# Layer 3 of a four-layer graph network: the edge network as a program of its own with longer lags, and a pipelined node network

**Trace summary.** One profiled execution on the slowest core, in us unless ns is written; L12 is line 12 of the kernel. 1 busy time (PEld: TensorE's weight loads), 2 busy tenths in 40 slices (PEclk: granted clock), 3 DMA queues, 4 the chain that ended last, 5 costly groups with the idle time before them and its releaser, 6 DMA issues. The chain is left out here.

```text
span 16790.4 us, 304093 instructions
## 1 busy us (share of the span) xinstructions
PE 8731.3 (52%) x49436; PEld 7500.6 (45%) x49437; DVE 10725.7 (64%) x42546; ACT 4897.3 (29%) x17581; POOL 8398.0 (50%) x8728
## 2 busy tenths in 40 slices
PE   1000000777777444444774677777777775333334
PEld 1000000777777344444663566666666664333333
DVE  9999993777777633333663577777777777444442
ACT  0022222555555211111001355555555553000001
POOL 0277777666666377777000233333333331777772
PEclk9999999888888555555895788888888886555555
DMA  0000000111111211111330111111111112211112
GB/s 15 13 15 15 15 15 16 30 29 29 29 29 29 26 35 35 35 35 32 87 84 18 30 29 29 29 29 29 29 29 29 29 29 26 32 27 27 27 27 23
DMA packets 1531767, 492.36 MB, mean 29 GB/s; under 512 B 1300175, under 2 KB 1419783, under 8 KB 1531375
## 3 DMA queue, kind: packets, MB, share of 16 engines
q0 software_dynamic: 279040, 306.31, 8.8%
q1 hardware_dynamic: 1252334, 182.62, 7.3%
HBM read 393.01 MB, written 98.20 MB: 29 GB/s over the span
## 5 line engine op out<-in xcount | busy, mean ns | idle before, releaser
L586 POOL DMA_INDIRECT rows<-a_dram,win x1760 | 1660.6, 944 | 4403.9 <-DMA win<-recd_dram 3973.9
L529 POOL DMA_INDIRECT recd_dram<-rec,pos_st x1680 | 1678.7, 999 | 1207.2 <-ACT pos_st L452 693.6
L586 POOL DMA_INDIRECT rows<-xl_dram,win x1760 | 1678.1, 953 | 986.5 <-DMA win<-recd_dram 502.2
L847 POOL DMA_INDIRECT recs_dram<-rows,place x1760 | 1711.4, 972 | 713.2 <-issue 525.6
L1001 POOL DMA_INDIRECT rows<-h_dram,win x1760 | 1668.4, 948 | 780.8 <-issue 534.9
L656 PE MATMUL bank<-identb,shared 128*128 128x128 bf16 x3520 | 370.3, 233 | 3008.7 <-DVE shared L753 3007.5
L1014 PE MATMUL bank<-rows,ph 128*128 128x64 f32 x3520 | 853.1, 424 | 1531.6 <-DMA rows<-h_dram,win 1531.6
L656 PEld LDWEIGHTS bank<-identb,shared 128*128 128x128 bf16 x3520 | 263.2, 104 | 3042.3 <-issue 3032.4
L623 ACT ACTIVATE ph<-eh,nme 128x128 f32<-128x128 f32 x3520 | 1124.8, 390 | 1412.4 <-DVE nme L791 1406.9
L1014 PEld LDWEIGHTS bank<-rows,ph 128*128 128x128 f32 x3520 | 783.4, 327 | 1601.3 <-issue 1601.3
L600 ACT ACTIVATE eh<-shared,e 128x128 f32<-128x128 bf16 x3520 | 1123.8, 389 | 734.2 <-DVE e L1171 722.3
(11 more groups left out here) (245 smaller groups left out, 22028.8 us busy)
## 6 DMA issues: line engine op xcount, KB each, us to landing
win<-recd_dram SPq DMA_DIRECT2D x5280, 10.5 KB
shared<-recs_dram SPq DMA_DIRECT2D x520, 134.0 KB, 2.1
rows<-xl_dram,win POOLq DMA_INDIRECT x1760
recs_dram<-rows,place POOLq DMA_INDIRECT x1760
rows<-a_dram,win POOLq DMA_INDIRECT x1760
win<-recs_dram SPq DMA_DIRECT2D x1760, 1.5 KB
rows<-h_dram,win POOLq DMA_INDIRECT x1760
recd_dram<-rec,pos_st POOLq DMA_INDIRECT x1680
```

What stands on the lines that cost most here:

```text
L529: pool.indirect_dma_start(k.recd_dram, bass.IndirectOffsetOnAxis(ap=k.pos_st[:, half, c:c + 1].bitcast(U32), axis=0), k.rec[:, half, c, :] ...
L586: pool.indirect_dma_start(k.rows[:, g.at, i, columns], None, table, bass.IndirectOffsetOnAxis(ap=k.win[:, g.at, i, 0:1].bitcast(U32), axis ...
L847: pool.indirect_dma_start(k.recs_dram, bass.IndirectOffsetOnAxis(ap=k.place[:, g.at, i:i + 1].bitcast(U32), axis=0), k.rows[:, g.at, i, 0: ...
```

**Old kernel.**

| what | before |
|---|---|
| time, median of 3 runs | 16780.21 us (16768.79 to 16780.47) |
| profiled execution: its time, its span | 16792.17 us, 16790.4 us |
| busy over the span: VectorE, TensorE, GpSimd, ScalarE | 64%, 52%, 50%, 29% |
| edge network of layer 3, 10000 to 12000 us: granted TensorE clock | about 0.81 |
| node network, 9000 to 9300 us: granted TensorE clock | 0.50 |

**Reference program.**

```python
x = concatenate([nodes[snd], nodes[rcv], edg], -1)        # 64 + 64 + 16
q = x @ Wq + bq
h = layer_norm(relu(x @ W0 + b0), g0, beta0)
h = layer_norm(relu(h @ W1 + b1), g1, beta1)
logits = relu(h @ Wf + bf)
e = exp(logits - segment_max(logits, rcv)[rcv])
w = e / segment_sum(e, rcv)[rcv]
out = leaky_relu(segment_sum(q * w, rcv))
```

**Modification.** Layer 3 gets its own function, `mlp_edges`, with ten groups per loop body, lags 0 to 9, and buffers of ten. ReLU moves into the copies behind the transposes, since an inverse deviation is positive and the bias is then one per partition; `t` becomes one multiplication by the broadcast inverse deviation. Mask building and weighted sums, interleaved before, are separate stages. A deviation's variance is taken ahead of other VectorE work, and its Newton steps follow later in the turn, now for two groups three apart. The product bank of the first layer is doubled, the second layer's dot column is copied out by ScalarE. `mlp_nodes` is written out as a pipeline with lags 0 to 7. The other layers keep their order.

```diff
+R2 = 10
+def mlp_pipelined(eng, z, stages):
+    in_turns(eng, z.NG, z.NG, lambda at: 2 * z.NIT if at < R else 0, stages, R2)
+def unrolled(count, stages):
+    for t in range(count + max(lag for lags, _ in stages for lag in lags)):
+        for lags, what in stages:
+            groups = [Group(t - lag, t - lag, (t - lag) % R, 0) if 0 <= t - lag < count else None for lag in lags]
+            if any(groups):
+                what(*groups)
...
-    a.activation(k.hT[:, norm], k.bank[(4, 6)[norm]][:, 0:G // 2 * P], ACT.Copy).then_inc(s.hT_done[norm], 1)
+def mlp_copy0(a, k, m):
...
+    a.activation(k.hT[:, 0], turned_p(k, 0), ACT.Relu).then_inc(s.hT_done[0], 1)
+def mlp_copy1(a, k, m):
...
+    a.activation(k.hT[:, 1], turned_p(k, 1), ACT.Relu, bias=k.w1b[:]).then_inc(s.hT_done[1], 1)
...
+class Deviations:
+    def variances(self, v, g0, g1):
...
+        v.tensor_scalar(k.var[:], k.ss[:], 1.0 / D, EPS_MLP, ALU.mult, ALU.add).then_inc(s.var_done, 1)
+    def inverses(self, v, g0, g1):
...
+        link(v.tensor_scalar(rr.bitcast(I32), var.bitcast(I32), 1, None, ALU.logical_shift_right))
+        link(v.tensor_scalar(r.bitcast(I32), rr.bitcast(I32), -1.0, float(0x5F3759DF), ALU.mult, ALU.add))
+        for _ in range(3):
+            link(v.tensor_tensor(rr, r, r, ALU.mult))
+            link(v.scalar_tensor_tensor(rr, rr, -0.5, var, ALU.mult, ALU.mult))
+            link(v.scalar_tensor_tensor(r, rr, 1.5, r, ALU.add, ALU.mult))
...
-    for g in range(G):
-        last = v.scalar_tensor_tensor(k.t1[:, g, :], k.bank[5][:, g * P:g * P + D], k.rstd[:, 0, g:g + 1], k.w1b[:],
-                                      ALU.mult, ALU.add)
+    v.tensor_tensor(k.t1[:], k.bank[5 + two].rearrange("p (g d) -> p g d", g=G)[:, :, 0:D], over_features(k.rstd[:, 0]),
+                    ALU.mult).then_inc(s.t_done, 1)
...
+    a.activation(k.dots[:, two], second_p(k)[:, :, D], ACT.Copy)
+    a.activation(k.sq1[:, two], second_p(k)[:, :, 0:D], ACT.Square).then_inc(s.sq_done[1], 1)
...
+def mlp_edges(nc, z, k):
...
+            def load_windows(g):
+                after(sp, s.negT_done, g.c - R2 + 1)
+                after(sp, s.gathered[g.at], loaded(g) - 16 * G)
...
+            def gather(g):
+                after(pool, s.s_done, g.c - R2 + 1, alone=True)
+                after(pool, s.win_loaded[g.at], loaded(g), alone=True)
...
+            mlp_pipelined(a, z, [
+                ((2,), lambda g: mlp_copy0(a, k, first + g.n)), ((5,), lambda g: mlp_square1(a, k, g.two, first + g.n)),
+                ((7,), mask_logits),
+                ((4,), lambda g: mlp_copy1(a, k, first + g.n)),
+                ((0,), copy_one_hots), ((2,), lambda g: mlp_square0(a, k, g.two, first + g.n)), ((8,), exp_logits),
+                ((8,), exp_peaks)])
...
+            mlp_pipelined(pe, z, [
+                ((1,), load_blocks), ((9,), sums), ((8,), peaks_of_edges), ((1,), add_rows),
+                ((4,), lambda g: mlp_turn1(pe, k, first + g.n, first + z.NG)),
+                ((0,), turn_one_hots), ((2,), lambda g: mlp_first(pe, k, g.two, first + g.n)), ((7,), turn_logits),
+                ((1,), turn_rows), ((4,), lambda g: mlp_second(pe, k, first + g.n))])
...
+            def add_gathered(g):
...
+                v.tensor_tensor(k.zc, z0[:, :, 0:D], rows[:, :, 0:D], ALU.add)
+                v.tensor_tensor(rows[:, :, D:], z0[:, :, D:], rows[:, :, D:], ALU.add).then_inc(s.z_kept, 1)
...
+            mlp_pipelined(v, z, [
+                ((0,), one_hots), ((3,), lambda g: mlp_sums0(v, k, first + g.n)),
+                ((6,), lambda g: mlp_sums1(v, k, g.two, first + g.n)), ((3, 6), lambda g0, g1: dev.variances(v, g0, g1)),
+                ((1,), add_gathered), ((8,), minus_peaks_of_edges), ((9,), load_blocks), ((9,), add_sums),
+                ((3, 6), lambda g0, g1: dev.inverses(v, g0, g1)), ((3,), lambda g: mlp_t(v, k, g.two, first + g.n)),
+                ((6,), lambda g: mlp_logit(v, k, g.two, k.e[:, g.at], first + g.n)), ((7,), peaks)])
...
 def mlp_nodes(nc, io, z, k):
...
+            unrolled(groups, [
+                ((3,), lambda g: mlp_copy0(a, k, g.n)), ((6,), lambda g: mlp_square1(a, k, g.two, g.n)),
+                ((1,), copy_a), ((5,), lambda g: mlp_copy1(a, k, g.n)),
+                ((0,), copy_turned), ((3,), lambda g: mlp_square0(a, k, g.two, g.n))])
+            unrolled(groups, [
+                ((1,), ab), ((5,), lambda g: mlp_turn1(pe, k, g.n, groups)), ((0,), turn_nodes),
+                ((3,), lambda g: mlp_first(pe, k, g.two, g.n)), ((2,), turn_rows), ((5,), lambda g: mlp_second(pe, k, g.n))])
+            unrolled(groups, [
+                ((4,), lambda g: mlp_sums0(v, k, g.n)), ((7,), lambda g: mlp_sums1(v, k, g.two, g.n)),
+                ((4, 7), lambda g0, g1: dev.variances(v, g0, g1)), ((1,), keep_b), ((2,), own_rows),
+                ((4, 7), lambda g0, g1: dev.inverses(v, g0, g1)), ((4,), lambda g: mlp_t(v, k, g.two, g.n)),
+                ((7,), lambda g: mlp_logit(v, k, g.two, k.eself[:, g.n * G:(g.n + 1) * G], g.n))])
```

More of the change, by code:

```diff
@@ L128, in pipelined, with in_turns @@
 def pipelined(eng, z, layer, stages):
-    in_turns(eng, z.NG, (layer // 2) * z.NG, layer * z.NIT, stages)
-def in_turns(eng, count, first, used, stages):
-    nit = count // R
+    used = {0: 0, 1: z.NIT, 3: 2 * z.NIT + z.NIT2}[layer]
+    in_turns(eng, z.NG, 0, lambda at: used, stages)
+def mlp_pipelined(eng, z, stages):
+    in_turns(eng, z.NG, z.NG, lambda at: 2 * z.NIT if at < R else 0, stages, R2)
+def in_turns(eng, count, first, used, stages, r=R):
+    nit = count // r
     lag_max = max(lag for lags, *_ in stages for lag in lags)
-    lead = 1 + -(-lag_max // R)
+    lead = 1 + -(-lag_max // r)
     def turn(it, j):
-        for lags, what, *more in stages:
+        for lags, what in stages:
             groups = []
             for lag in lags:
-                n = R * it + (j - lag)
-                there = not isinstance(n, int) or 0 <= n < count + sum(more)
-                groups.append(Group(n, first + n, (j - lag) % R, used + it + (j - lag) // R + 1) if there else None)
+                n, at = r * it + (j - lag), (j - lag) % r
+                there = not isinstance(n, int) or 0 <= n < count
+                groups.append(Group(n, first + n, at, used(at) + it + (j - lag) // r + 1) if there else None)
             if any(groups):
                 what(*groups)
-    for t in range(lead * R):
-        turn(t // R, t % R)
+    for t in range(lead * r):
+        turn(t // r, t % r)
     with eng.Fori(lead, nit) as it:
-        for j in range(R):
+        for j in range(r):
             turn(it, j)
     for t in range(count, count + lag_max):
-        turn(t // R, t % R)
+        turn(t // r, t % r)
+def unrolled(count, stages):
+    for t in range(count + max(lag for lags, _ in stages for lag in lags)):
+        for lags, what in stages:
+            groups = [Group(t - lag, t - lag, (t - lag) % R, 0) if 0 <= t - lag < count else None for lag in lags]
+            if any(groups):
+                what(*groups)
 def counted(eng, n, body):
@@ L625, in exp_logits @@
                 last.then_inc(s.ph_done, 1)
[L627 to L635, removed]
+            pipelined(a, z, layer, [((6,), exp_peaks), ((5,), exp_logits), ((0,), copy_one_hots), ((2,), mask_logits)])
         @block.tensor
@@ L645, in sums @@
                 for i in range(G):
[L646 to L649, removed]
+                    last = pe.matmul(sum_w[:, i, :], k.ph[:, g.two, i, :], k.rows[:, g.at, i, 1:2 * D + 1], start=True, stop=True)
                 last.then_inc(s.s_done, 1)
@@ L698, in peaks_of_edges @@
                 last.then_inc(s.me_done, 1)
[L700 to L709, removed]
+            pipelined(pe, z, layer, [
+                ((0,), turn_one_hots), ((6,), sums), ((1,), load_blocks), ((3,), turn_logits), ((1,), add_rows),
+                ((4,), peaks_of_edges)])
         @block.vector
@@ L713, in _ @@
             start = Links(v, s.start_link, 4)
[L714 to L718, removed]
+            start.run(0)
+            v.memset(k.rows[:, :, :, 0:D], 0.0)
+            v.memset(k.rows[:, :, :, 2 * D:2 * D + 1], 1.0).then_inc(s.ones_set, 1)
+            v.wait_ge(s.table_in, 16)
             start(v.tensor_tensor(k.fresh[:, 1:z.STEPS], k.b128[:, 1:z.STEPS], k.b128[:, 0:z.STEPS - 1], ALU.not_equal))
@@ L791, in minus_peaks_of_edges @@
                 v.tensor_scalar(k.nme[:, g.two], me_p, -1.0, None, ALU.mult).then_inc(s.nme_done, 1)
[L793 to L805, removed]
-                    ((2,), lambda g: mlp_t(v, k, first + g.n)), ((1,), add_gathered), ((4,), load_blocks), ((4, 0), add_sums_and_one_hots),
-                    ((3,), peaks), ((2,), lambda g: mlp_sums(v, k, 1, first + g.n)),
-                    ((1,), lambda g: mlp_sums(v, k, 0, first + g.n)), ((3,), minus_peaks_of_edges),
-                    ((1,), rstds, 1), ((2,), lambda g: mlp_logit(v, k, k.e[:, g.at], first + g.n))])
-            else:
```

(271 more changed lines are left out.)

246 lines of the change are left out of this document (93 added, 153 removed).

**After the run.** Slower: a run takes 1.5% more time than it did.

| | before | after |
|---|---|---|
| time, median of 3 runs | 16780.21 us | 17027.73 us (17019.24 to 17030.04) |
| span of the profiled execution | 16790.4 us | 17016.7 us |
| busy: VectorE, TensorE, GpSimd, ScalarE | 64%, 52%, 50%, 29% | 62%, 53%, 49%, 26% |
| node network, first turn of nodes to first gather of the edges | 8841 to 9377: 536 us | 8843 to 9002: 159 us |
| edge network, from there to the last weighted sum | 9377 to 14137: 4760 us | 9002 to 14360: 5358 us |

The ratio of after to before is 1.0149, 95% interval 1.0129 to 1.0169: 1.5% slower, clear of the noise. The node network gives back 377 us, the edge network takes 598 us more: that is 221 us of the 226 us between the spans.

The account below looks back on a forecast made before the run. VectorE was taken to bound the edge network: work 8.7, loop 0.3, new waits 0.4, so 9.4 us a group, saving 595 us; the TensorE-bound node network saves 250 us. Sum 845 us: 15,940 us, range 15,600 to 16,350.

Parts of the forecast that it names:

- The new lags end VectorE's waits for ScalarE's squares: Edge network: square and reduction fall into different turns, so VectorE's 1.85 us of idling for cc and the squares goes.
- t costs 0.4 us less: Edge network, VectorE: t falls from four instructions (0.85 us) to one on 256 elements, about 0.4 us less.
- the split addition: Edge network, VectorE: the split addition of gathered rows costs 0.1 us more.
- the separate sums: Edge network, VectorE: weighted sums no longer interleaved with the masks expose their chain, about 0.45 us more.
- VectorE's own turn is 8.7 us: Edge network: VectorE's own work is 8.7 us a group after the change, against about 8.56 us before.
- the loop's turn 0.3 us: Edge network: the turn of the loop costs VectorE 0.3 us a group, against 0.36 us before.
- New waits cost 0.4 us a group: Edge network: 0.4 us a group allowed for new waits, as TensorE is busy 9.5 us a group and a ring exists.
- The ring was named: Edge network: TensorE's peak products, row additions and logit turns form a ring with VectorE's peaks; covered by 0.4 us allowed.
- the lump: Edge network: the single allowance of 0.4 us a group for new waits.
- The node network saves 250 us: Node network: 528 us for 25 groups becomes some 280 us when pipelined, bounded by TensorE's 9.6 us a group.
- A deeper order could close a ring at over 11.5 us a group, 16,860 us: Edge network: ring through TensorE, ScalarE and VectorE costs 330 us more, eats the nodes' gain; chance of slower 0.06.

**Why the prediction was wrong.**

The main cause of the slower time is the order of stages on two engines. In the edge network the change moved VectorE's peaks from ahead of the Newton steps to behind them, while TensorE kept doing the receivers' row additions behind the peak products. So VectorE's peaks, TensorE's peak products and row additions, and VectorE's work from the gathered rows to the next peaks follow each other in every turn: a ring, 12.2 us a group against 10.75 us before. With the row additions put ahead of the peak products and nothing else altered, the changed kernel took 15868.7 us instead of 17027.73 us; with the peaks put back ahead of the Newton steps instead, 15919.65 us.

The ring became this long on both engines. On VectorE 6.70 us lie on average between the gathered rows and the next peaks, where 3.84 us lay before. On TensorE the same products took 4.70 us instead of 3.19 us, at a granted clock of 0.59 instead of 0.97. As an estimate from these averages, a ring with the products at 3.19 us would take 12.2 - 1.5 = 10.7 us, as long as a turn before: the order alone would eat the gain in the edge network, and the lower clock inside the ring makes the loss. Why the clock was lower there is not shown. TensorE waited 2.2 us a group for the peaks just ahead of these products, but six idle transposes put into that wait moved neither the clock of the stretch (0.78) nor the time (17025.61 us).

- *The new lags end VectorE's waits for ScalarE's squares.* Right: 257.7 us of idle time in 2000 us became 0.0.
- *t costs 0.4 us less, the split addition and the separate sums cost a little more, VectorE's own turn is 8.7 us and the loop's turn 0.3 us.* Near in sum, in part by luck: with the row additions ahead of the peak products a group took 9.5 us (211 in 2000 us), where the forecast was 9.4 us. But 0.4 us of the forecast were for new waits for other engines, and VectorE's trace there shows none; 0.49 us a group (103.0 us) went instead into its own issue time ahead of the weighted sums, where it loads the block numbers.
- *New waits cost 0.4 us a group.* This is the step that failed. The ring was named, but given a lump as if its engines overlapped, and not added up. VectorE's wait for the row additions alone was 2.6 us a group (428.3 us in 164 groups). The pieces could be read in the trace of before: on TensorE peak products 0.95 us and row additions 1.10 and 1.06 us, 3.1 us together; on VectorE about 0.7 us for the gathered rows, four sums of 0.3 us, eleven Newton steps of 0.2 us, t and logits 0.8 us, peaks 1.3 us, 6.2 us together. That is 9.3 us, as much as the whole turn forecast, before any hand-over between the engines and the loading of block numbers; measured were 5.48 us from the scan of the peaks through TensorE to the gathered rows and 6.70 us on VectorE. The fall of the clock could not be read from these rows. The reason given for the lump, that TensorE is busy 9.5 us a group, added up rows that overlap: its busy time was 1525.70 us in 186 groups, 8.2 us each.
- *The node network saves 250 us.* The mechanism was right and the size too small: 377 us (536 to 159 us). TensorE was costed at the clock of 0.50 that it had in the serial chain; with the work pipelined the clock was 0.86 and a group took 5.07 us instead of the 9.6 us of its products at 0.50. TensorE did bound it: it was busy for 126.58 us of the 159 us, 5.06 us a group.
- *A deeper order could close a ring at over 11.5 us a group, 16,860 us.* That is nearly the case that came, at 12.2 us a group and 17027.73 us, though the ring that came goes through TensorE and VectorE alone. A chance of 0.06 for slower was far too low for an order whose ring was known and not summed.

The repeated gap on VectorE, its wait for the row additions, might be read as a lack of buffers. The Trainium skill, in "Perfetto Trace Analysis", section "Optimization Strategy", says that the same gap repeating on the engine that should be saturated can mean too little SBUF or PSUM for the next tile. Here it did not: the swap in TensorE's order added no buffer, and of the 428.3 us ahead of the gathered rows 2.6 us were left. The same section's advice, to find the semaphore behind the gap and make the dependency start sooner, agrees with both swaps.

**What to carry to other kernels.**

When stages of a software pipeline are put into per-engine orders, walk each engine's list together with the waits and add up every closed way that goes from one engine to another and back within a turn; no turn can be shorter than the longest of them, however little each engine has to do. Price TensorE's part of it at both clock levels: here its products took 3.19 us a turn in one order and 4.70 us in the other. Two signs told of the ring in this case: two engines that waited for each other while VectorE was busy 60% and TensorE 74% of the stretch, and work added in a wait that cost nothing (0.91 us a group on VectorE, 0.8 us on TensorE did not show in the time). It was opened by moving one stage in one list, ahead of the wait that it does not need.

**What was not expected of the hardware.**

In the node network the same eight products with a 64-row weight (bank<-wqa,hTn) took 2.04 us at the granted clock of 0.50 before and 1.16 us in the pipelined stage, whose clock was 0.86. Before, TensorE was busy for 233.77 of 536 us, in the pipeline for 126.58 of 159 us: with the gaps taken out, the price of the work itself came near half. In the edge network the mean clock of a stretch hid what mattered: 0.78 over the stretch, 0.59 during the products of the ring. 0.8 us of idle transposes in each wait of TensorE did not raise the clock of the stretch, 0.78 with and without them.
